# A decoder layer on eight cores: last projections by tile, score biases in TensorE's pauses, and a third subtraction of maxima on TensorE

## Chip, cores and metric

The kernel runs on 8 cores of one Trainium2 chip, each with 4 of the 32 batches (256 tokens, two tiles of 128). The metric is the device time of the slowest core in microseconds.

## What is computed

One decoder layer: a recurrent attention with a fast-weight state, a cross-attention with rotary positions and a softmax, and a mixture of one shared and two of eight routed experts, each behind a layer norm and with a residual. The middle part is where the change acts:

```python
x = x + recurrent_attention(layernorm(x))      # state = retention * state + Gamma * (v k^T); y = (W + state) q; y @ out_w.T
# cross-attention, 16 heads of 8, 64 queries and 64 keys in each batch
q = rope((layernorm(x) @ Wq.T).reshape(b, s, 16, 8))
k = rope((ctx @ Wk.T).reshape(b, s, 16, 8)); v = (ctx @ Wv.T).reshape(b, s, 16, 8)
scores = einsum("bnhd,bmhd->bhnm", q, k) / sqrt(8)
scores = where(mask & causal, scores, -inf)
x = x + einsum("bhnm,bmhd->bnhd", softmax(scores), v).reshape(b, s, 128) @ Wo.T + bo
x = x + experts(layernorm(x))
```

## The kernel before

The work is placed by hand on the engines, each of which runs its instructions in the written order and waits on semaphores. The recurrent attention is cut into four row tiles: VectorE multiplies and scans them, GpSimd (the last half row: VectorE) multiplies the states by q, and TensorE sums the projections of all eight half rows into one bank for each token tile. ScalarE copies that sum out as x1, and from it TensorE makes q (with its layer norm's scale left to the exponential) and x1 transposed, whose statistics VectorE takes. The scores lie in eight banks, one for each token tile and group of four heads, on top of a bias (mask and causal) that TensorE writes first. The softmax goes in five pieces of one or two groups: VectorE takes the row maxima, the maxima are subtracted by TensorE (pieces 0 and 1) or VectorE (2 to 4), ScalarE exponentiates, TensorE transposes, and the transposed pieces are copied out for the product with the values. The experts behind are a long row of TensorE products.

Of the kernel before, what the change touches and what calls it, by code (L numbers as in the profile page):

```python
# [19 lines left out]
NT = TOK // 128  # L20
# [11 lines left out]
NP = len(PIECES)  # L32
LAST_PIECE = [max(n for n in range(NP) if PIECES[n][0] == j) for j in range(NT)]
FOLDED = 3
PE_SHIFTS = (0, 1)
DVE_SHIFTS = tuple(n for n in range(NP) if n not in PE_SHIFTS)
DVE_COPIES = (1,)
ACT_COPIES = tuple(n for n in range(NP) if n not in DVE_COPIES)
# [5 lines left out]

HEBB = [(0, 0, 1), (0, 1, 2), (1, 0, 2), (2, 0, 2), (3, 0, 2)]
SCANS = [(0, 0, 1), (0, 1, 2), (1, 0, 2), (2, 0, 1), (2, 1, 2), (3, 0, 1), (3, 1, 2)]
POOL_READS = [(0, 0, 2), (1, 0, 2), (2, 0, 1), (2, 1, 2), (3, 0, 1)]


def step_of(steps, r, i):  # L50
# [27 lines left out]
def build(nc, a, out):  # L78
    ctx = ExitStack()
    with ctx:  # L80
# [127 lines left out]
        wq_bank = bank[0][:, 0:2 * D]  # L208
        bias_bank = bank[4][:, 256:256 + NT * SEQ].rearrange("q (t m) -> q t m", t=NT)
        attn_bank = [bank[6][:, 0:128], bank[7][:, 0:128]]  # L210
        x1_bank = [bank[6][:, 0:D], bank[7][:, 0:D]]
        qx_bank = [b[:, 0:256].rearrange("q (n d) -> q n d", n=2) for b in (bank[4], bank[5])]
        turn_bank = [bank[0], bank[2], bank[4], bank[6], bank[7]]
        y_bank = [bank[1][:, 384:512], bank[5][:, 384:512]]
        inv_bank = [bank[0][:, 0:128], bank[6][:, 0:128]]
        cross_bank = [bank[1][:, 256:256 + D], bank[5][:, 256:256 + D]]
        gate_bank = bank[0][:, 0:NT * 2 * EXPERTS].rearrange("q (t n e) -> q t n e", t=NT, n=2)
        h1_bank, h3_bank = [bank[6], bank[1]], [bank[7], bank[3]]
# [139 lines left out]
        @block.gpsimd  # L358
        def _(pool):

            pool.memset(zero[:, :], 0.0).then_inc(warm_ready, 1)
            pool.memset(neg_half[:, :], -0.5).then_inc(half_ready, 1)
            pool.memset(all_ones[:, :], 1.0).then_inc(ident_ready, 1)
            pool.wait_ge(ident_ready, 1)
            pool.affine_select(ident, all_ones[:, :], pattern=[[-1, 128]], compare_op=ALU.is_equal, fill=0.0, base=0,
                               channel_multiplier=1).then_inc(ident_ready, 1)
            pool.memset(euler[:, :], float(np.e)).then_inc(half_ready, 1)
            pool.memset(decay[:, :, :, 0:1], 0.0).then_inc(decay_zero, 1)
            pool.memset(vblk.ap(), 0.0).then_inc(vblk_zero, 1)
            pool.wait_ge(half_ready, 2)  # L370

            def inv_std(s, t):

                pool.wait_ge(var_done[s], t + 1)
                pool.tensor_tensor(rstd[s][:, t:t + 1], var_eps[s][:, t:t + 1], neg_half[:, :], ALU.pow).then_inc(rstd_done[s], 1)  # L375

            for t in range(NT):
                inv_std(0, t)


            pool.wait_ge(lam_step, 3)
            for r in range(IP):
                pool.tensor_copy(decay[:, 2 * r:2 * r + 2, :, 1:], decay_rows(r)).then_inc(decay_ready, 1)

            def low_weights(experts):

                for e in experts:
                    pool.wait_ge(w_hi_ready, e + 2)
                    pool.tensor_tensor(w_in_lo[:, e], w_in[:, e], w_in_hi[:, e].bitcast(F32), ALU.subtract).then_inc(w_lo_ready, 1)  # L389


            pool.wait_ge(kq_out, 2)
            for r, i0, i1 in POOL_READS:
                pool.wait_ge(state_done, step_of(SCANS, r, i1 - 1))
                pool.tensor_tensor(prod[:, r, i0:i1], state[:, r, i0:i1], qT[:, :].unsqueeze(1).broadcast_to([128, i1 - i0, TOK]),  # L395
                                   ALU.mult).then_inc(pool_prod_done, 1)

            pool.wait_ge(w_hi_ready, 1)
            pool.tensor_tensor(wg_lo, wg, wg_hi.bitcast(F32), ALU.subtract).then_inc(w_lo_ready, 1)
            low_weights(range(LOW_EARLY))  # L400


            for t in range(NT):
                pool.wait_ge(var_done[1], t + 1)
                pool.tensor_tensor(q_scale[:, t:t + 1], var_eps[1][:, t:t + 1], neg_half[:, :], ALU.pow).then_inc(rstd_done[1], 1)
            for n in range(FOLDED):
                j, g0, g1 = PIECES[n]
                pool.wait_ge(probs_done, n + 1)
                pool.tensor_tensor(fold_2[:, n], probs[:, j, g0:g1, :, 0:SEQ // 2], probs[:, j, g0:g1, :, SEQ // 2:SEQ], ALU.add).then_inc(fold_done, 1)
                pool.wait_ge(fold_done, 2 * n + 1)  # L410
                pool.tensor_tensor(fold_4[:, n], fold_2[:, n, :, :, 0:SEQ // 4], fold_2[:, n, :, :, SEQ // 4:SEQ // 2], ALU.add).then_inc(fold_done, 1)
            pool.wait_ge(inv_widened, NT)
            low_weights(range(LOW_EARLY, LOW_FOLDED))

            for t in range(NT):
                inv_std(2, t)
            low_weights(range(LOW_FOLDED, LOW_NORM))

            pool.wait_ge(neg_logit_done, 1)
            pool.tensor_tensor(gate_e.ap(), euler[:, :].unsqueeze(2).broadcast_to([128, NT, EXPERTS]), neg_logit.ap(), ALU.pow).then_inc(gate_exp, 1)  # L420
            pool.wait_ge(weight_ready, 1)
            low_weights(range(LOW_NORM, LOW_POOL))
# [126 lines left out]
        def _(pe):  # L549
# [53 lines left out]
            def project(r, i):  # L603

                pe.wait_ge(w_gamma_ready, 2 * r + i + 1)
                last = r == IP - 1 and i == 1
                if not last:
                    pe.wait_ge(pool_prod_done, step_of(POOL_READS, r, i))
                for t in range(NT):
                    if last:  # L610
                        pe.wait_ge(prod_done, t + 1)
                    m = mm(attn_bank[t], w_gamma[:, 2 * r + i, :], prod[:, r, i, tile(t)], start=False, stop=last, skip_group_check=True)  # L612
                    if last:
                        m.then_inc(attn_mm, 1)

            for t in range(NT):
                pe.wait_ge(xT_done[0], t + 1)
# [39 lines left out]
            m.then_inc(bias_mm, 1)  # L657
            pe.wait_ge(wq_ready, 1)
            score_bias_under(0)
            for r in range(1, IP):  # L660
                for i in range(2):
                    project(r, i)

            pe.wait_ge(state_done, len(SCANS))
            pe.wait_ge(most_done, 1)

            for t in range(NT):
                pe.wait_ge(xT_done[1], t + 1)
                for n in range(2):
                    m = mm(qx_bank[t][:, n, :], wq_c[:, n, :], xT[1][:, tile(t)], start=True, stop=True, skip_group_check=True)  # L670
                m.then_inc(q_mm, 1)

            for t in range(NT):
                turn(x1_bank[t], xT[1][:, tile(t)], ident).then_inc(x1_turned, 1)
            pe.wait_ge(vblk_done, PAIRS * SIDES)
            for g in range(1, GROUPS):
                score_bias_under(g)

            def score(j):
                if j == 0:  # L680
# [19 lines left out]
                           start=False, stop=True, skip_group_check=True)  # L700
                m.then_inc(pe_shifted, 1)

            def turn_probs(n):
                j, g0, g1 = PIECES[n]
                pe.wait_ge(probs_done, n + 1)
                for g in range(g0, g1):
                    for e in range(SIDES):
                        tr = turn(turn_bank[n][:, tile(SIDES * (g - g0) + e)],  # L708
                                  probs[:, j, g, PAIRS * e:PAIRS * e + PAIRS].rearrange("q p m -> q (p m)"), ident)
                tr.then_inc(probs_turned, 1)  # L710

            def wait_copied(n):

                if n in DVE_COPIES:
                    pe.wait_ge(probsT_by_dve, DVE_COPIES.index(n) + 1)
                else:
                    pe.wait_ge(probsT_done, ACT_COPIES.index(n) + 1)

            def values(pieces):
                for n in pieces:  # L720
# [10 lines left out]
            def spread_inv(j):  # L731

                pe.wait_ge(inv_widened, j + 1)
                wait_copied((0, 3)[j])
                mm(inv_bank[j], inv_wide[:, j].rearrange("q h d -> q (h d)"), ident, start=True, stop=True,  # L735
                   skip_group_check=True).then_inc(inv_spread, 1)

# [10 lines left out]
            cross_residual(0)  # L748
            score(0)

            pe.wait_ge(q_rot, NT)
            for g in range(2):
                score_bias_under(GROUPS + g)
            cross_residual(1)
            pe.wait_ge(stat_done[1], NT)
            for g in range(2, GROUPS):
                score_bias_under(GROUPS + g)
            score(1)
            shift(0)
            shift(1)  # L760
            turn_probs(0)
            turn_probs(1)
            turn_probs(2)
            values((0, 1))
# [4 lines left out]
            values((3, 4))  # L769
            spread_inv(1)  # L770
            cross_out(0)
            keep_busy(BUSY["between_cross"], bank[7])
            cross_out(1)
            keep_busy(BUSY["at_stats"], bank[7])

# [80 lines left out]
        def _(dve):  # L856
# [104 lines left out]
                rotate(t)  # L961


            for t in range(NT):
                dve.wait_ge(x1_turned, t + 1)
                norm_stats(1, t)
            def scale_var(t):

                dve.wait_ge(aggr_done[1], t + 1)
                if t == 0:  # L970
                    dve.wait_ge(poison_eps_ready, 1)
                dve.tensor_scalar(var_eps[1][:, t:t + 1], mean_var[1][:, t, 1:2], float(HD), poison_eps[:, t:t + 1], ALU.mult, ALU.add).then_inc(var_done[1], 1)

            norm_var(1, 0)
            scale_var(0)

            def row_max(n):
                j, g0, g1 = PIECES[n]
# [16 lines left out]
                    dve.tensor_reduce(row_sum[:, j, g0:g1], probs[:, j, g0:g1], AX.X, ALU.add).then_inc(row_sum_done, 1)  # L995

            row_max(0)
            row_max(1)
            norm_var(1, 1)
            row_max(2)  # L1000
            scale_var(1)
            for n in DVE_SHIFTS:
                if n > 2:
                    row_max(n)
                shift(n)

            def invert(j):
# [207 lines left out]
```

## Time and profile before

| | us |
|---|---|
| time, median of 3 (lowest to highest) | 59.92 (59.69 to 60.06) |
| the profiled execution's own time | 59.71 |
| its span on the slowest core, first to last instruction | 58.0 (57.2 to 58.0 over the cores) |
| busy in the span: TensorE products / VectorE / ScalarE / GpSimd | 52.3 / 40.9 / 27.9 / 26.1 |
| busy from 17.3 to 19.6: TensorE / VectorE / ScalarE / GpSimd | 1.81 / 0.52 / 2.02 / 2.30 |
| busy from 19.6 to 22.8 | 3.20 / 3.06 / 1.86 / 0.88 |
| busy from 22.8 to 27.2 | 3.75 / 3.96 / 3.04 / 2.85 |
| busy from 27.2 to 31.0 | 3.80 / 2.93 / 3.43 / 2.46 |

Moments are counted from the start of the span. In the rows PE is TensorE's products, PEld its weight loads, DVE VectorE, ACT ScalarE, POOL GpSimd. L699 is line 699 of the kernel; where a helper holds the instruction, all its uses share the line. A product in f32 shows as two records. The granted TensorE clock is 1.00 in all four stretches.

### The profile page before, as it was taken

To read this page: it belongs to the slowest core of one execution; us is meant where nothing else is said; L and a number is where in the kernel's file an instruction comes from. 1 tells how busy PE (TensorE), PEld (TensorE's weight loads), DVE (VectorE), ACT (ScalarE), POOL (GpSimd) and SP (SyncE) were. 2 spreads that over 40 slices of the span, in tenths; PEclk is the share of its full clock that TensorE was granted. 3 is DMA by queue.
4 is the path that set the end of the run, shared out by engine and by line. 5 is a ranking of instruction groups with operands and counts; after the bars stand their busy time and mean duration, and the time that the engine had idled before them with its cause. 6 is when DMAs were issued, how large, how long until landed. Compare 5 with 4: busy or idle time off the path is not lost.

```text
span 58.0 us, 1273 instructions; the slowest of 8 cores (57.2 to 58.0 us)
## 1 busy us (share of the span) xinstructions
PE 52.3 (90%) x450; PEld 42.4 (73%) x450; DVE 40.9 (71%) x118; ACT 27.9 (48%) x70; POOL 26.1 (45%) x40
## 2 busy tenths in 40 slices
PE   4999999999967999986999599999999999999930
PEld 1334588689956965754784179999999999999920
DVE  0975159999992499987958733499997966743840
ACT  0370343399998980489799944403404214044000
POOL 5715780087969703389556997960170000000000
PEclk9999999999999999999999999999999999999998
DMA  0595999999998400000000000000000000000002
GB/s 0 164 261 82 354 336 298 274 320 356 295 333 316 189 13 12 0 0 6 11 0 0 0 0 0 0 0 0 0 11 0 0 0 0 0 0 0 0 25 65
DMA packets 1896, 5.39 MB, mean 93 GB/s; under 512 B 355, under 2 KB 1123, under 8 KB 1763
## 3 DMA queue, kind: packets, MB, share of 16 engines
q1 hardware_dynamic: 1597, 5.05, 27.9%
q10 hardware_dynamic: 294, 0.28, 2.2%
q8 instruction: 3, 0.05, 0.3%
q14 instruction: 2, 0.02, 0.1%
HBM read 5.20 MB, written 0.13 MB: 92 GB/s over the span
## 4 chain that ended last, share of the span: by engine, by line
PE 69%; DVE 14%; issue 6%; ACT 3%; POOL 2%; DVEq 0%; ACTq 0%
PE banks L784 23%; PE banks L845 14%; PE banks L556 8%; DVE banks L917 5%; DVE state L925 4%; PE banks L699 3%; PE banks L727 3%; ACT probs L508 2%; PE banks L708 2%; PE banks L689 2%; PE banks L573 2%; PE banks L670 2%; PE banks L612 2%; PE banks L646 2%; PE banks L735 1%
## 5 line engine op out<-in xcount | busy, mean ns | idle before, releaser
L546 ACT ACTIVATE silu<-banks 128x512 f32<-128x512 f32 x9 | 5.4, 598 | 14.0 <-PE banks L784 14.0
L784 PE MATMUL banks<-x_hi,w_in_hi 128*128 128x256 f32 x36 | 10.9, 303 | 0.0
L784 PE MATMUL banks<-x_hi,w_in_lo 128*128 128x256 f32 x36 | 10.1, 281 | 0.0
L784 PE MATMUL banks<-x_lo,w_in_hi 128*128 128x256 f32 x36 | 10.0, 282 | 0.0
L1079 DVE TENSOR_TENSOR hid<-banks,silu 128x512 f32<-128x512 f32 (+1 forms) x10 | 6.3, 635 | 5.0 <-ACT silu L546 3.7
L389 POOL TENSOR_TENSOR w_in_lo<-w_in,w_in_hi 128x512 fp32r<-128x512 f32 x6 | 7.6, 1274 | 4.5 <-DVE weight L1125 3.2
L845 PE MATMUL banks<-w,hid 128*128 128x128 f32 x72 | 9.4, 275 | 0.0
L845 PEld LDWEIGHTS banks<-w,hid 128*128 128x128 f32 x72 | 8.8, 191 | 0.0
L784 PEld LDWEIGHTS banks<-x_hi,w_in_hi 128*128 128x128 f32 x36 | 6.8, 189 | 0.1
L784 PEld LDWEIGHTS banks<-x_hi,w_in_lo 128*128 128x128 f32 x36 | 6.8, 189 | 0.0
L784 PEld LDWEIGHTS banks<-x_lo,w_in_hi 128*128 128x128 f32 x36 | 6.7, 188 | 0.0
L556 PE MATMUL banks<-const-float32-0.0,zero 128*128 128x512 bf16 x17 | 6.7, 543 | 0.0
L395 POOL TENSOR_TENSOR prod<-state,qT 128x256 f32<-128x256 f32 (+1 forms) x5 | 4.7, 948 | 4.2 <-ACT qT L451 3.2
L477 ACT ACTIVATE w_in_hi<-w_in 128x512 fp32r<-128x512 f32 x9 | 5.1, 620 | 0.0
L1094 DVE SCALAR_TENSOR_TENSOR x<-banks,weight,x 128x128 f32<-128x128 f32 x16 | 4.9, 344 | 0.2
L612 PE MATMUL banks<-prod,w_gamma 128*128 128x128 f32 x32 | 4.3, 282 | 0.5 <-POOL prod L395 0.5
L612 PEld LDWEIGHTS banks<-prod,w_gamma 128*128 128x128 f32 x32 | 4.0, 191 | 0.9 <-issue 0.7
L925 DVE TENSOR_TENSOR_SCAN state<-decay,banks 128x256 f32<-128x256 f32 (+1 forms) x6 | 4.4, 768 | 0.1
L556 PEld LDWEIGHTS banks<-const-float32-0.0,zero 128*128 128x128 bf16 x17 | 2.1, 129 | 3.2 <-issue 2.5
L375 POOL TENSOR_TENSOR rstd<-var_eps,neg_half 128x1 f32<-128x1 f32 x4 | 2.2, 556 | 2.3 <-DVE var_eps L866 2.2
L708 PE MATMUL banks<-ident,probs 128*128 128x128 f32 x16 | 2.6, 287 | 0.7 <-ACT probs L508 0.7
L420 POOL TENSOR_TENSOR gate_e<-euler,neg_logit 128x16 f32<-128x16 f32 x1 | 2.9, 2907 | 0.4 <-DVE neg_logit L1099 0.4
(138 smaller groups left out, 96.1 us busy)
## 6 DMA issues: line engine op xcount, KB each, us to landing
w_in<-in_w_in SPq DMA_DIRECT2D x3, 768.0 KB, 9.5
w<-in_w SPq DMA_DIRECT2D x1, 1152.0 KB, 15.0
outp<-in_outp SPq DMA_DIRECT2D x1, 704.0 KB, 5.8
kv<-in_kv SPq DMA_DIRECT2D x1, 256.0 KB, 5.3
cross<-in_cross SPq DMA_DIRECT2D x1, 224.0 KB, 6.2
wqkv<-in_wqkv ACTq DMA_DIRECT2D x1, 192.0 KB, 5.5
x<-in_x SPq DMA_DIRECT2D x1, 128.0 KB, 2.4
out<-x SPq DMA_DIRECT2D x2, 64.0 KB, 1.6
```

Of the source, the lines that this page charges most:

```text
L389: pool.tensor_tensor(w_in_lo[:, e], w_in[:, e], w_in_hi[:, e].bitcast(F32), ALU.subtract).then_inc(w_lo_ready, 1)
L395: pool.tensor_tensor(prod[:, r, i0:i1], state[:, r, i0:i1], qT[:, :].unsqueeze(1).broadcast_to([128, i1 - i0, TOK]), ALU.mult).then_inc(po ...
L477: act.activation(w_in_hi[:, e], w_in[:, e], ACT.Copy).then_inc(w_hi_ready, 1)
L546: act.activation(silu[:, e % 2], h1_bank[e % 2].rearrange("q (f n) -> q f n", f=FCH), ACT.Silu).then_inc(silu_done, 1)
L556: mm(dst, zero_bf, zeros, start=True, stop=True, skip_group_check=True)
L612: m = mm(attn_bank[t], w_gamma[:, 2 * r + i, :], prod[:, r, i, tile(t)], start=False, stop=last, skip_group_check=True)
L708: tr = turn(turn_bank[n][:, tile(SIDES * (g - g0) + e)], probs[:, j, g, PAIRS * e:PAIRS * e + PAIRS].rearrange("q p m -> q (p m)"), ident)
L784: return mm(dst[:, TOK * f:TOK * f + TOK], w[:, e, which, 128 * f:128 * f + 128], x_part[:, :], start=start, stop=stop, skip_group_check=True)
L845: m = mm(down_bank[e % 2][t], hid[:, e % 2, f, tile(t)], w2[:, e, f, :], start=(f == 0), stop=(f == FCH - 1), skip_group_check=True)
L925: dve.tensor_tensor_scan(out, decay[:, 2 * r + i0:2 * r + i1].rearrange("q i b n -> q (i b n)"), rows_of(r, i0, i1), 0.0, ALU.mult, ALU.ad ...
L1079: dve.tensor_tensor(hid[:, e % 2, f], h3_bank[e % 2].rearrange("q (f n) -> q f n", f=FCH)[:, f], silu[:, e % 2, f], ALU.mult).then_inc(hid ...
L1094: dve.scalar_tensor_tensor(x[2][:, t, :], down_bank[e % 2][t], share, x[2][:, t, :], ALU.mult, ALU.add).then_inc(added, 1)
```

## The change

- The last half row but one is multiplied by GpSimd in two instructions, one for each token tile, and the last two projections go tile by tile (`project_last`) instead of half row by half row.
- The biases under scores 1, 2 and 5 are written ahead of the last projections, 3 and 4 behind them, 7 between q's two products, 6 ahead of the second tile's scores. q's products and x1's transposes move to other parts of the banks for it.
- VectorE takes the first maximum directly behind the rotations, ahead of x1's statistics.
- TensorE subtracts the maxima of piece 2 as well, ahead of the transposes of piece 1; piece 0's subtraction goes ahead of the second tile's scores.
- The transposed pieces and the spread inverses lie in other banks; pieces 3 and 4 reuse those of 0 and 1.

```diff
DIFF
```

## Rows read from the trace of the kernel before

**Rows 1.** Timeline from 17.3 us, ScalarE and TensorE: start, duration, engine, line, operation.
```profile
17.23 0.89 ACT L483 ACTIVATE km<-k_rope,small 128x256 f32<-128x256 f32 x2
...
18.40 0.62 ACT L488 ACTIVATE xT<-banks,small 128x128 f32<-128x128 f32 x2 [0.28 <-PE banks L612]
...
18.91 1.13 PE L670 MATMUL banks<-xT,wq_c 128*128 128x128 f32 x8 [0.33 <-ACT xT L488]
```

**Rows 2.** Chain that ended last, 20.8 to 27.4 us: start, duration, what.
```profile
20.81 0.62 PE banks L689 x16
...
22.82 1.95 PE banks L699 x8
...
25.91 0.73 ACT probs L508
...
26.68 0.66 PE banks L708 x4
```

**Rows 3.** Timeline from 21.7 us, VectorE: the first two maxima.
```profile
21.70 1.28 DVE L980 TENSOR_REDUCE smax<-banks 128x8 f32<-128x512 f32 x2
```

More of the change, by code:

```diff
@@ L34 @@
 FOLDED = 3
-PE_SHIFTS = (0, 1)
+PE_SHIFTS = (0, 1, 2)
 DVE_SHIFTS = tuple(n for n in range(NP) if n not in PE_SHIFTS)
@@ L46 @@
 SCANS = [(0, 0, 1), (0, 1, 2), (1, 0, 2), (2, 0, 1), (2, 1, 2), (3, 0, 1), (3, 1, 2)]
-POOL_READS = [(0, 0, 2), (1, 0, 2), (2, 0, 1), (2, 1, 2), (3, 0, 1)]
+POOL_READS = [(0, 0, 2), (1, 0, 2), (2, 0, 1), (2, 1, 2)]
 def step_of(steps, r, i):
@@ L210, in build @@
         attn_bank = [bank[6][:, 0:128], bank[7][:, 0:128]]
-        x1_bank = [bank[6][:, 0:D], bank[7][:, 0:D]]
-        qx_bank = [b[:, 0:256].rearrange("q (n d) -> q n d", n=2) for b in (bank[4], bank[5])]
-        turn_bank = [bank[0], bank[2], bank[4], bank[6], bank[7]]
+        x1_bank = [bank[6][:, 256:384], bank[6][:, 384:512]]
+        qx_bank = [b[:, 256:512].rearrange("q (n d) -> q n d", n=2) for b in (bank[4], bank[7])]
+        turn_bank = [bank[0], bank[2], bank[3], bank[0], bank[2]]
+        turn_bank_free = {3: 0, 4: 1}
         y_bank = [bank[1][:, 384:512], bank[5][:, 384:512]]
-        inv_bank = [bank[0][:, 0:128], bank[6][:, 0:128]]
+        inv_bank = [bank[6][:, 0:128], bank[7][:, 0:128]]
         cross_bank = [bank[1][:, 256:256 + D], bank[5][:, 256:256 + D]]
@@ L396, in _ @@
                                    ALU.mult).then_inc(pool_prod_done, 1)
+            pool.wait_ge(state_done, step_of(SCANS, IP - 1, 0))
+            for t in range(NT):
+                pool.tensor_tensor(prod[:, IP - 1, 0, tile(t)], state[:, IP - 1, 0, tile(t)], qT[:, tile(t)], ALU.mult).then_inc(pool_prod_done, 1)
             pool.wait_ge(w_hi_ready, 1)
@@ L605, in project, with project_last @@
                 pe.wait_ge(w_gamma_ready, 2 * r + i + 1)
-                last = r == IP - 1 and i == 1
-                if not last:
-                    pe.wait_ge(pool_prod_done, step_of(POOL_READS, r, i))
+                pe.wait_ge(pool_prod_done, step_of(POOL_READS, r, i))
                 for t in range(NT):
[L610 to L614, printed above, removed]
+                    mm(attn_bank[t], w_gamma[:, 2 * r + i, :], prod[:, r, i, tile(t)], start=False, stop=False, skip_group_check=True)
+            def project_last(t):
+                r = IP - 1
+                pe.wait_ge(w_gamma_ready, HD)
+                pe.wait_ge(pool_prod_done, len(POOL_READS) + t + 1)
+                mm(attn_bank[t], w_gamma[:, 2 * r, :], prod[:, r, 0, tile(t)], start=False, stop=False, skip_group_check=True)
+                pe.wait_ge(prod_done, t + 1)
+                mm(attn_bank[t], w_gamma[:, 2 * r + 1, :], prod[:, r, 1, tile(t)], start=False, stop=True, skip_group_check=True).then_inc(attn_mm, 1)
             for t in range(NT):
@@ L659, in _, with q_product @@
             score_bias_under(0)
-            for r in range(1, IP):
+            for r in range(1, IP - 1):
                 for i in range(2):
                     project(r, i)
-            pe.wait_ge(state_done, len(SCANS))
+            pe.wait_ge(vblk_done, PAIRS * SIDES)
+            score_bias_under(1)
+            pe.wait_ge(state_done, step_of(SCANS, 2, 1))
+            score_bias_under(2)
+            score_bias_under(5)
+            for t in range(NT):
+                project_last(t)
+            score_bias_under(3)
             pe.wait_ge(most_done, 1)
-            for t in range(NT):
+            score_bias_under(4)
+            def q_product(t):
                 pe.wait_ge(xT_done[1], t + 1)
+                if t == 1:
+                    score_bias_under(7)
                 for n in range(2):
-                    m = mm(qx_bank[t][:, n, :], wq_c[:, n, :], xT[1][:, tile(t)], start=True, stop=True, skip_group_check=True)
+                    m = mm(qx_bank[t][:, n, :], wq_c[:, n, :], xT[1][:, tile(t)], start=False, stop=True, skip_group_check=True)
                 m.then_inc(q_mm, 1)
             for t in range(NT):
+                q_product(t)
+            for t in range(NT):
                 turn(x1_bank[t], xT[1][:, tile(t)], ident).then_inc(x1_turned, 1)
-            pe.wait_ge(vblk_done, PAIRS * SIDES)
-            for g in range(1, GROUPS):
-                score_bias_under(g)
             def score(j):
@@ L701, in shift, with wait_copied @@
                 m.then_inc(pe_shifted, 1)
+            def wait_copied(n):
+                if n in DVE_COPIES:
+                    pe.wait_ge(probsT_by_dve, DVE_COPIES.index(n) + 1)
+                else:
+                    pe.wait_ge(probsT_done, ACT_COPIES.index(n) + 1)
             def turn_probs(n):
@@ L705, in turn_probs @@
                 pe.wait_ge(probs_done, n + 1)
+                if n in turn_bank_free:
+                    wait_copied(turn_bank_free[n])
                 for g in range(g0, g1):
@@ L710, in turn_probs @@
                 tr.then_inc(probs_turned, 1)
[L712 to L717, printed above, removed]
             def values(pieces):
@@ L733, in spread_inv @@
                 pe.wait_ge(inv_widened, j + 1)
-                wait_copied((0, 3)[j])
                 mm(inv_bank[j], inv_wide[:, j].rearrange("q h d -> q (h d)"), ident, start=True, stop=True,
@@ L749, in _ @@
             score(0)
-            pe.wait_ge(q_rot, NT)
-            for g in range(2):
-                score_bias_under(GROUPS + g)
             cross_residual(1)
+            shift(0)
             pe.wait_ge(stat_done[1], NT)
-            for g in range(2, GROUPS):
-                score_bias_under(GROUPS + g)
+            score_bias_under(6)
             score(1)
-            shift(0)
             shift(1)
             turn_probs(0)
+            shift(2)
             turn_probs(1)
@@ L771, in _ @@
             cross_out(0)
-            keep_busy(BUSY["between_cross"], bank[7])
+            keep_busy(BUSY["between_cross"], bank[3])
             cross_out(1)
@@ L961, in _ @@
                 rotate(t)
-            for t in range(NT):
-                dve.wait_ge(x1_turned, t + 1)
-                norm_stats(1, t)
             def scale_var(t):
@@ L972, in scale_var @@
                 dve.tensor_scalar(var_eps[1][:, t:t + 1], mean_var[1][:, t, 1:2], float(HD), poison_eps[:, t:t + 1], ALU.mult, ALU.add).then_inc(var_done[1], 1)
-            norm_var(1, 0)
-            scale_var(0)
             def row_max(n):
@@ L997, in _ @@
             row_max(0)
+            dve.wait_ge(x1_turned, NT)
+            for t in range(NT):
+                norm_stats(1, t)
+            norm_var(1, 0)
+            scale_var(0)
             row_max(1)
@@ L1002, in _ @@
             for n in DVE_SHIFTS:
-                if n > 2:
-                    row_max(n)
+                row_max(n)
                 shift(n)
```

## Prediction

> The change acts between the end of the first attention's scans (17.1 us) and the cross-attention's values (27.3 us). From 20.8 us TensorE's instruction order bounds this stretch nearly without a gap: scores, two subtractions, transposes, values, outputs.
>
> Front: the last projections by tile let x1's first copy start once ScalarE is free. ScalarE ends its head masks at 18.12 us and copied at 18.40 [rows 1], so at most 0.28 us comes forward there, however early the projections end. q's products then start at about 18.65. Score biases that move into earlier pauses clear TensorE, so the first scores start near 20.35 instead of 20.81 [rows 2].
>
> Middle: the first maximum no longer waits behind the statistics. It starts when the second rotation ends, about 20.8 us instead of 21.70 [rows 3], takes 0.64, and the first subtraction runs at about 21.55 to 22.53. The gain shrinks after that, since TensorE works in order: bias and second scores 0.11 + 0.62, second subtraction 0.98 (half of 1.95 [rows 2]), first transposes 0.58, and now the third subtraction, another 0.98. It ends at about 25.8. VectorE loses a subtraction of 0.69 us, but that isn't what the third exponential waits for: it starts near 25.85 instead of 25.91, the third transposes near 26.6 instead of 26.68 [rows 2]. The second transposes, now behind the third subtraction, end near 26.3, and VectorE's copy of them lands at about 27.2, just ahead of the values. Behind that, TensorE runs the same work. So almost a microsecond won at the first maximum is spent on 0.98 us more of TensorE; sum about -0.1 us.
>
> It ends slower if the second transposes' copy, pushed behind the third subtraction, becomes the last thing the values wait for while the subtractions also start late: 0.7 us more, 60.6 us.
>
> I forecast 59.8 us, range 59.35 to 60.25; chances: faster by over 1% 0.19, within 1% 0.69, slower by over 1% 0.12.

## The result and the profile after

The core lines of the change (`...` marks what is cut out):

```diff
-PE_SHIFTS = (0, 1)
+PE_SHIFTS = (0, 1, 2)
-POOL_READS = [(0, 0, 2), (1, 0, 2), (2, 0, 1), (2, 1, 2), (3, 0, 1)]
+POOL_READS = [(0, 0, 2), (1, 0, 2), (2, 0, 1), (2, 1, 2)]
...
-        x1_bank = [bank[6][:, 0:D], bank[7][:, 0:D]]
-        qx_bank = [b[:, 0:256].rearrange("q (n d) -> q n d", n=2) for b in (bank[4], bank[5])]
-        turn_bank = [bank[0], bank[2], bank[4], bank[6], bank[7]]
+        x1_bank = [bank[6][:, 256:384], bank[6][:, 384:512]]
+        qx_bank = [b[:, 256:512].rearrange("q (n d) -> q n d", n=2) for b in (bank[4], bank[7])]
+        turn_bank = [bank[0], bank[2], bank[3], bank[0], bank[2]]
+        turn_bank_free = {3: 0, 4: 1}
...
+            pool.wait_ge(state_done, step_of(SCANS, IP - 1, 0))
+            for t in range(NT):
+                pool.tensor_tensor(prod[:, IP - 1, 0, tile(t)], state[:, IP - 1, 0, tile(t)], qT[:, tile(t)], ALU.mult).then_inc(pool_prod_done, 1)
...
+            def project_last(t):
+                r = IP - 1
+                pe.wait_ge(w_gamma_ready, HD)
+                pe.wait_ge(pool_prod_done, len(POOL_READS) + t + 1)
+                mm(attn_bank[t], w_gamma[:, 2 * r, :], prod[:, r, 0, tile(t)], start=False, stop=False, skip_group_check=True)
+                pe.wait_ge(prod_done, t + 1)
+                mm(attn_bank[t], w_gamma[:, 2 * r + 1, :], prod[:, r, 1, tile(t)], start=False, stop=True, skip_group_check=True).then_inc(attn_mm, 1)
...
+            score_bias_under(1)
+            pe.wait_ge(state_done, step_of(SCANS, 2, 1))
+            score_bias_under(2)
+            score_bias_under(5)
+            for t in range(NT):
+                project_last(t)
+            score_bias_under(3)
             pe.wait_ge(most_done, 1)
...
+            score_bias_under(4)
...
             cross_residual(0)
             score(0)
-            pe.wait_ge(q_rot, NT)
-            for g in range(2):
-                score_bias_under(GROUPS + g)
             cross_residual(1)
+            shift(0)
             pe.wait_ge(stat_done[1], NT)
-            for g in range(2, GROUPS):
-                score_bias_under(GROUPS + g)
+            score_bias_under(6)
             score(1)
-            shift(0)
             shift(1)
             turn_probs(0)
+            shift(2)
             turn_probs(1)
...
             row_max(0)
+            dve.wait_ge(x1_turned, NT)
+            for t in range(NT):
+                norm_stats(1, t)
+            norm_var(1, 0)
+            scale_var(0)
             row_max(1)
...
             for n in DVE_SHIFTS:
-                if n > 2:
-                    row_max(n)
+                row_max(n)
                 shift(n)
```

The changed kernel takes 61.59 us (61.34 to 61.79), the kernel before beside it 59.9: ratio 1.0275, interval 1.0232 to 1.0317. It is slower by 1.7 us, where about 0.1 us less was forecast.

Each execution has its time and the spans of its cores. The four of the changed kernel took 61.79, 61.55, 61.64 and 61.34 us at longest spans of 58.4, 58.7, 58.3 and 58.3. The time less the longest span is 2.85 to 3.4 us. In the kernel before it is 59.71 - 58.0 = 1.7 us. So of the 1.7 us lost, some 0.3 to 0.4 lie inside the span and about 1.4 outside it. Executions in which some cores had a lower granted clock (mostly 0.84 to 0.95; some of the first runs below, and all of the last three with the kernel before beside them) serve for the time less the longest span alone.

The page of the changed kernel, its first lines and its queues that fetch instructions:

```profile
span 58.4 us, 1280 instructions; the slowest of 8 cores (57.6 to 58.4 us)
...
PE 53.2 (91%) x453; PEld 43.3 (74%) x454; DVE 40.6 (70%) x117; ACT 28.1 (48%) x70; POOL 26.2 (45%) x41
...
q8 instruction: 3, 0.05, 0.3%
q14 instruction: 2, 0.02, 0.1%
```

The page of the kernel before, for comparison:

```profile
PE 52.3 (90%) x450; PEld 42.4 (73%) x450; DVE 40.9 (71%) x118; ACT 27.9 (48%) x70; POOL 26.1 (45%) x40
...
q8 instruction: 3, 0.05, 0.3%
```

The DMA view of the changed kernel from the span's end to 64.8 us (the second row is the rate in 40 slices of 0.16 us):

```profile
core 6 of [0, 1, 2, 3, 4, 5, 6, 7], span 58.4 us
...
GB/s 0 0 0 0 0 0 0 0 0 0 0 0 0 0 102 0 0 0 0 0 0 0 0 0 0 0 0 0 0 0 0 0 0 0 0 0 0 0 0 0
DMA packets 1, 0.02 MB, mean 3 GB/s; under 512 B 0, under 2 KB 0, under 8 KB 0
...
q8 instruction: 1, 0.02, 1.4%
```

A fourth block of 16 KB is fetched about 2.3 us behind the span (slice 14 begins at 60.64 us) and takes 1.4% of 16 engines for 6.4 us, that is 1.4 us. It shows on six of the eight cores, on each 2.3 us behind that core's span, and takes 0.9 to 1.4 us. The same view of the kernel before, from 58.0 to 64.4 us:

```profile
core 5 of [0, 1, 2, 3, 4, 5, 6, 7], span 58.0 us
...
DMA packets 0, 0.00 MB, mean 0 GB/s; under 512 B 0, under 2 KB 0, under 8 KB 0
```

Inside the span, the timeline's rows that answer to [rows 1]:

```profile
18.25 0.66 ACT L492 ACTIVATE xT<-banks,small 128x128 f32<-128x128 f32 x2
...
18.68 0.71 PE L689 MATMUL banks<-xT,wq_c 128*128 128x128 f32 x4
```

The chain that ended last, answering to [rows 2] (L707 scores, L717 subtractions, L735 transposes, L747 values):

```profile
20.47 0.72 PE banks L707 x16
21.19 0.02 issue
21.22 0.70 DVE smax L991
21.92 0.14 issue
22.05 1.10 PE banks L717 x4
23.16 0.11 PE banks L653
23.27 0.62 PE banks L707 x16
23.89 1.06 PE banks L717 x4
24.95 0.44 PE banks L735 x4
25.39 0.88 PE banks L717 x4
...
26.36 0.70 ACT probs L512
...
27.10 0.66 PE banks L735 x4
27.75 0.58 PE banks L747 x32
```

The timeline of VectorE, answering to [rows 3]: the first and the third maximum.

```profile
21.22 0.69 DVE L991 TENSOR_REDUCE smax<-banks 128x8 f32<-128x512 f32 x1 [0.23 <-PE banks L707]
...
23.95 0.69 DVE L991 TENSOR_REDUCE smax<-banks 128x8 f32<-128x512 f32 x1 [0.63 <-PE banks L707]
```

Of the chain before, beside [rows 2], the second scores and the first values:

```profile
22.20 0.62 PE banks L689 x16
...
27.34 0.17 PE banks L727
```

The first scores start 0.34 us earlier (20.47, before 20.81). From there to the values it takes 27.75 - 20.47 = 7.28 us, before 27.34 - 20.81 = 6.53. So 0.75 us are lost in the middle and 0.41 in all on this pair of cores; the middle of the eight spans rises from 57.7 to 58.0 us.

### The profile page after: what moved, and what is told of

Read it like the earlier page. It is cut to its first block, busy times and chain, and to the rows that moved or that the text cites. A ratio compares the mean times of both kernels' runs of the same rounds, so it can differ in the third digit from the quotient of the medians.

```text
span 58.4 us, 1280 instructions; the slowest of 8 cores (57.6 to 58.4 us)
## 1 busy us (share of the span) xinstructions
PE 53.2 (91%) x453; PEld 43.3 (74%) x454; DVE 40.6 (70%) x117; ACT 28.1 (48%) x70; POOL 26.2 (45%) x41
## 4 chain that ended last, share of the span: by engine, by line
PE 85%; DVE 5%; ACT 2%; issue 2%; POOL 1%; ACTq 0%
PE banks L801 23%; PE banks L862 14%; PE banks L560 8%; PE banks L717 5%; PE banks L612 5%; PE banks L602 3%; PE banks L747 3%; PE banks L735 3%; PE banks L707 2%; PE banks L577 2%; PE banks L689 2%; PE banks L594 2%; PE banks L653 2%; PE banks L755 1%; PE banks L572 1%
## 5 line engine op out<-in xcount | busy, mean ns | idle before, releaser
L396 POOL TENSOR_TENSOR prod<-state,qT 128x512 f32<-128x512 f32 (+1 forms) x4 | 4.0, 1003 | 3.5 <-ACT qT L455 3.0
L717 PE MATMUL banks<-smax,neg_ident 128*128 128x256 f32 x12 | 3.3, 394 | 0.5 <-DVE smax L991 0.5
L512 ACT ACTIVATE probs<-banks,q_scale 128x512 f32<-128x512 f32 x3 | 2.1, 687 | 3.1 <-POOL q_scale L409 1.9
L991 DVE TENSOR_REDUCE smax<-banks 128x8 f32<-128x512 f32 (+1 forms) x5 | 2.9, 579 | 0.9 <-PE banks L707 0.9
L612 PE MATMUL banks<-prod,w_gamma 128*128 128x128 f32 x24 | 3.2, 281 | 0.0
```

Of the source, the lines that this page charges most:

```text
L717: m = mm(bank[GROUPS * j + g][:, 0:PER_GROUP * SEQ], neg_ident[:, :], smax[:, j, g].unsqueeze(2).broadcast_to([128, PER_GROUP, SEQ]), star ...
```

## Experiments

**Eight TensorE instructions more in the kernel before** (a_before_split).

```diff
-            keep_busy(WARM_UP, bank[7])
+            keep_busy(WARM_UP - 4, bank[7])
+            for n in range(8):
+                mm(bank[7][:, 0:256], zero_bf, zeros[:, 0:256], start=True, stop=True, skip_group_check=True)
```

> The kernel before, with four of TensorE's eleven warm-up products of 512 columns each written as two of 256: the same columns, 8 TensorE instructions more (4 weight loads, 4 products), as many as the third subtraction adds. Theory (length of TensorE's instruction stream): the stream now ends in one more 16 KB instruction block, which is fetched behind the last instruction of the span, as in the changed kernel; the span stays at 57.9 to 58.0 us, the time rises by 1.2 to 1.4 us to about 61.2, and the trace shows one packet of the instruction queue behind the span. Rival (the order of work that the change made causes the time outside the span): nothing of that order is here, so the time stays at 59.9 and no packet appears.

Measured: 60.19, 60.67 and 60.80 us, ratio 1.017 (1.0084 to 1.0255), longest spans 58.0 to 58.2 as before. A fourth execution, not in the ratio, took 61.53 us at full clock on all cores, with a longest span of 58.4. The time less the span was 2.0, 2.7, 2.7 and 3.1 us, beside 1.67 to 1.98 (median 1.72) in the kernel before. The execution with a trace was the one at 2.0, and it shows no packet behind the span on any core, against the expectation. So eight instructions without any of the new order bring time outside the span, in three of four executions and by between 1.0 and 1.4 us; that a packet was behind the span in these three isn't shown.

**Eight TensorE instructions fewer in the changed kernel** (b_fewer_waits). Waits go that an earlier wait of TensorE already covers; the trace then has 37 wait instructions of TensorE instead of 45. The other places, not shown here, are of the same kind: further waits for the context's load, the transposed normalised tiles, the negated identity, the gamma weights and the scans.

```diff
-                pe.wait_ge(ident_ready, 2)
+                if (s, t) == (0, 0):
+                    pe.wait_ge(ident_ready, 2)
...
-                if n in turn_bank_free:
-                    wait_copied(turn_bank_free[n])
```

> The changed kernel, without eight waits of TensorE that an earlier wait of the same engine already covers: the same work in the same order, 8 TensorE instructions fewer, so the stream is as long as that of the kernel before. Theory (length of the stream): no packet of the instruction queue behind the span, and 1.2 to 1.4 us of the time go away: 60.2 to 60.4 us at an unchanged span of 58.3 to 58.4, which leaves what the new order costs inside the span, 0.3 to 0.5 us. Rival (order of work): 61.6 us as the changed kernel, since the order is the same.

Measured: 59.94 to 60.63 us in eight executions, ratio 1.0076 (1.0033 to 1.0120); time less span 1.9 to 2.1 us in all ten; no packet behind the span:

```profile
core 0 of [0, 1, 2, 3, 4, 5, 6, 7], span 58.7 us
...
DMA packets 0, 0.00 MB, mean 0 GB/s; under 512 B 0, under 2 KB 0, under 8 KB 0
```

That is the DMA view from 58.7 to 65.1 us; the other seven cores show none either. The same work in the same order takes 1.0275 - 1.0076 = 0.020 of the time less, 1.2 us, with eight wait instructions gone. The order of work is ruled out as the cause of that part. From the first scores to the values it still takes 28.09 - 20.81 = 7.28 us.

**The third subtraction back on VectorE** (c_third_on_dve).

```diff
-PE_SHIFTS = (0, 1, 2)
+PE_SHIFTS = (0, 1)
...
-            shift(2)
...
             for n in DVE_SHIFTS:
-                row_max(n)
+                if n > 2:
+                    row_max(n)
                 shift(n)
```

> The changed kernel with the third subtraction back on VectorE, in its old place ahead of the fourth maximum; all else of the change stays. TensorE's stream is 9 instructions shorter than that of the changed kernel. Theory (length of the stream): no packet behind the span, the time falls by at least 1.2 us, to between 59.9 and 60.3. Inside the span: if TensorE's 0.88 to 0.98 us for the third subtraction set the third exponential (26.36 us), the exponential now starts when ScalarE has copied the first transposes, near 26.2, and the span ends 0.1 to 0.2 us earlier than with the third subtraction on TensorE, at about 58.1 to 58.2; if the late first maximum (21.22 us, behind the first scores) is what costs, most of the 0.4 us of the span stays. Rival (order of work causes the time outside the span): only what the third subtraction moved goes, and 1 us of time outside the span stays with the rest of the new order, 61 us or more.

Measured: 60.26 to 60.43 us in four executions, ratio 1.0070 (1.0038 to 1.0103), three of them a little above the 59.9 to 60.3 expected; a fifth, not in the ratio, took 61.32 with one core's span at 59.3. The time less span is 1.9 to 2.0 in all five, and no packet is behind the span on any core. The time is that of the run with fewer waits, so inside the span it makes no measurable difference here which engine makes the third subtraction. The chain shows why: VectorE's copy of the second transposes (L1051) now ends last ahead of the values.

```profile
20.53 0.72 PE banks L707 x16
...
21.28 0.70 DVE smax L990
...
22.12 1.10 PE banks L717 x4
23.22 0.11 PE banks L653
23.33 0.66 PE banks L707 x16
24.02 0.69 DVE smax L990
24.71 0.12 DVE var_eps L985
24.83 0.60 DVE probs L995
...
27.01 0.61 DVE probsT L1051
...
27.75 0.65 PE banks L747 x32
```

The way from the first scores to the values is 27.75 - 20.53 = 7.22 us, as long as with the subtraction on TensorE. What both kernels share is the second scores, 2.80 us behind the first (23.33 - 20.53 here, 23.27 - 20.47 with the subtraction on TensorE), where the kernel before had 22.20 - 20.81 = 1.39.

**Another eight instructions in the changed kernel** (d_after_split): the edit of the first run, in the changed kernel.

> The changed kernel with four warm-up products written as two of 256 columns each: another 8 TensorE instructions, 16 more than in the kernel before. Theory (a step at a block's end): the time stays at 61.5 to 61.8 us, one packet behind the span as in the changed kernel, since the same block is fetched once. Rival (a price for each instruction, 1.3 us for 8): another 1.3 us, 62.9 us.

Measured: 60.97 us in the one execution, half a microsecond below the range expected, time less span 2.3 us; six cores show the fourth packet, one of them while TensorE still ran. So there is no price for each instruction: eight more cost nothing further. The core whose fetch ends last is not the one with the longest span (58.7 us on core 5); its DMA view from 60.3 to 62.3 us has slices of 0.05 us:

```profile
core 2 of [0, 1, 2, 3, 4, 5, 6, 7], span 58.2 us
...
GB/s 0 0 328 0 0 0 0 0 0 0 0 0 0 0 0 0 0 0 0 0 0 0 0 0 0 0 0 0 0 0 0 0 0 0 0 0 0 0 0 0
...
q8 instruction: 1, 0.02, 2.7%
```

The fetch starts at 60.41 us and ends at 61.29.

**The changed kernel again, beside the two runs that follow** (e_after_again), with no edit.

> The changed kernel unaltered, on the same chip as the two runs beside it, to measure the time outside the span (time less the longest span) in the same place. Both theories: 61.3 to 61.8 us, time less span 2.8 to 3.4 us against 1.7 in the kernel before, and one packet of the instruction queue behind the span on most cores.

Measured: time less span 2.4 to 3.1 us (median 2.5) in nine executions, the kernel before beside it 1.67 to 1.98 (median 1.8); the fourth packet behind the span on six cores. A second chip shows the same, somewhat smaller: most executions lie below the 2.8 to 3.4 us expected.

The traces show why the size varies. In three traced executions a packet behind the span ends late. The end of the fetch that ended last, counted from its own core's start, was 62.10 us in the changed kernel, 61.29 with eight instructions more, and 63.46 here; the time of the execution was 61.79, 60.97 and 63.15. It is 0.3 us less each time, though these fetches began 2.3, 2.2 and 1.8 us behind their core's span and took 1.41, 0.88 and 0.92 us. So the end of the execution follows the end of the last fetch; where the 0.3 us come from isn't shown.

**66 idle instructions more in the changed kernel** (f_after_more_waits). Two such waits go into one instruction.

```diff
-            keep_busy(WARM_UP, bank[7])
+            for n in range(WARM_UP):
+                keep_busy(1, bank[7])
+                if n < 11:
+                    for _ in range(12):
+                        pe.wait_ge(warm_ready, 1)
```

> The changed kernel with 66 more TensorE instructions that do nothing: waits on a semaphore that has long come, 6 behind each of the eleven warm-up products, in time that TensorE spends on the product before. Theory (where the block's end falls): with 66 instructions more the last block of instructions is asked for while the experts still run, so its fetch shows inside the span, at about 50 to 56 us, and nobody waits for it at the end: time less span falls back from about 3.1 to 1.7 to 2.1 us, and the time falls to 60.1 to 60.5 us although the stream is longer. Rival (each further TensorE instruction costs time outside the span): 8 cost 1.3 us, so 66 more cost far over 5 us. Rival (the new order of work costs it): as the changed kernel, 61.3 to 61.8 us.

Measured: time less span 1.95 to 2.01 us in all six executions. The forecast of the time itself missed: the waits were not free, the spans of the cores at full clock rose by 4 us (about 62.4 against 58). About half of that is in the warm-up, whose eleven products with the waits took 6.88 us instead of 4.87. The products just behind it then ran longer too (four of 128x128 took 1.06 us instead of 0.61); why isn't shown, and behind about 13 us the loss stays as it is. The page now counts the fourth packet inside the span, and the DMA view from 54 to 58 us shows when (slices of 0.1 us, so at 56.7):

```profile
q8 instruction: 4, 0.07, 0.4%
```

```profile
GB/s 0 0 0 0 0 0 0 0 0 0 0 0 0 0 0 0 0 0 0 0 0 0 0 0 0 0 0 164 0 0 0 0 0 0 0 0 0 0 0 0
```

It shows inside the span on all eight cores, and none behind it. Here a longer stream of TensorE has less time outside the span: its last block is fetched 7.7 us before this core's span ends. TensorE had then started 941 to 955 (by core) of its some 1021 recorded instructions (waits included); the kernels with 946 or 947 (the kernel before, the run with fewer waits, the one with the third subtraction on VectorE) fetch no fourth block, and of those with 955 some cores do and some don't. This also shows that q8 carries TensorE's instructions, as nothing else was added and the fetch came earlier.

**Eight idle instructions more in the kernel before** (g_before_eight_waits): the same loop with two waits, which go into one instruction, behind each of the first eight products.

> The kernel before with 8 more TensorE instructions that do nothing, waits on a semaphore that has long come, one behind each of the first eight warm-up products. Theory (length of the stream): the span stays at 57.9 to 58.2 us, time less span rises from 1.7 to between 2.5 and 3.1 us, the time is 60.6 to 61.2 us. Rival (the order of the changed kernel): no change, 59.9 us.

Measured: time less span 1.94, 2.55, 1.89, 2.20, 1.92 and 2.85 us, against a median of 1.8 before. Three of six pay, three don't. The forecast of 2.5 to 3.1 held for two. In the traced execution (1.89) one core of eight shows the packet; its fetch ends at 62.54 us, too early to set the 63.09 us of that execution.

## Why the prediction was wrong

**Main cause: a fetch of instructions behind the kernel's last instruction.** The prediction worked out only what happens inside the profile's span, from the first to the last instruction, and put any change of the time outside it at nothing without a reason. That is the step that failed most. Of the 1.7 us by which the changed kernel is slower, about 1.4 lie outside: its time less its longest span (over the eight cores) is 2.85 to 3.4 us, before it was 1.7. The third subtraction adds two products to TensorE's program, which stand in the trace as eight more records (450 products and 450 weight loads became 454 of each, one of the products missing from the slowest core's trace). With these eight, one more 16 KB block of instructions is fetched on six of the eight cores, about 2.3 us after the core's span has ended. The fetch takes 0.9 to 1.4 us, on the slowest core 1.4, and none of the kernel's work runs beside it:

```profile
q8 instruction: 1, 0.02, 1.4%
```

That row of the instruction queue (one packet, 0.02 MB, 1.4% of 16 engines) is from the 6.4 us behind the span of the changed kernel; before, that stretch holds no packet. Two edits that leave the work and its order as they are show that it is the moment of this fetch and not the new order. With waits taken out that earlier waits of TensorE already cover, eight instructions, the same order of work took 60.2 us, 1.0076 of the time before (1.0033 to 1.0120), the packet was gone and the time less span fell to 1.9 to 2.1 us. With 66 idle instructions added, the same block was fetched at 56.7 us, inside the span, and the time less span was 1.95 to 2.01 us against 2.4 to 3.1 without them on the same chip. The moments agree as well: in the three traced executions where such a fetch ends late (the changed kernel on two chips, and once with eight instructions more), the time is 0.3 us less than the end of the last fetch, counted from its core's start (61.79 against 62.10, 63.15 against 63.46, 60.97 against 61.29). In the last of these the fetch is on a core whose span is 0.5 us shorter than the longest.

The Trainium skill's page "Runtime: NRT & Kernel Launch", section "Instruction fetch mechanics", says that instruction memory is refilled in 16 KiB blocks of 256 instructions, the next one while the current one runs, and that crossing a block's end is mostly hidden. The trace agrees on the size (0.02 MB in one packet). For a block fetched behind the span the measurement differs from "mostly hidden": with eight wait instructions fewer and no such fetch the kernel was 1.2 us faster.

**What stays open here.** Eight instructions added to the kernel before cost time outside the span too, but not in each execution (time less span 2.0, 2.7, 2.7 and 3.1 us as split products; 1.9 to 2.85 as idle waits). No execution of the higher kind has a trace, so why an equal number of instructions brings the fetch more surely in the changed kernel isn't settled, nor why it starts between 1.0 and 2.4 us behind the span. Without the packet the changed kernel still has 1.95 us outside the span instead of 1.72; no run explains these 0.2 us.

**The front, right within 0.15 us.** That ScalarE's head masks bound the copy of x1 (the residual stream behind the first attention), so that at most 0.28 us comes forward there, held: the masks ended at 18.22 us and the copy started at 18.25 instead of 18.40. The first scores started at 20.47, forecast 20.35, before 20.81.

**The first maximum, the step that failed inside the span.** VectorE's first row maximum was to start when the second rotation ends, at 20.8 us. The rotation's last instruction ended at 20.98, but the maximum started only at 21.22 and waited for TensorE's first scores:

```profile
21.22 0.69 DVE L991 TENSOR_REDUCE smax<-banks 128x8 f32<-128x512 f32 x1 [0.23 <-PE banks L707]
```

From the start of the scores to the maximum that waits for their first half it took 0.75 us; the prediction left 0.45 between the two and did not count this wait. The second tile has the same 0.75 (23.20 to 23.95). The maximum then took 0.69 instead of 0.64 and the hand-over to TensorE 0.14. So TensorE's first subtraction of maxima started at 22.05 us and not at 21.55, and these 0.5 us went through unchanged into the sum that ends at the third transposes: the third exponential started at 26.36, forecast 25.85, the third transposes at 27.10, forecast 26.6. No other term of that sum was off by more than 0.15 us. Against the kernel before, the third transposes came 0.42 us later instead of 0.08 earlier, on the slowest core of each.

**That the gain is spent again, right; how much, wrong; on what, only in part.** The prediction had 0.9 us won at the first maximum and nearly all of it spent on the third subtraction's 0.98 us of TensorE. Won at the maximum were 0.48 us (21.22 instead of 21.70), the subtraction took 0.88, and more was spent than won. With that subtraction put back on VectorE the kernel took 60.4 us, 1.0070 of the time before, within the noise the same as with it on TensorE and the waits removed; VectorE's chain then ended last, and from the first scores to the values it took 7.22 us against 7.28 and, before the change, 6.53. What both have in common is that the second scores stand behind the first maximum and the first subtraction and start 2.80 us behind the first scores, before 1.39, and that the third maximum waits 0.63 us for them. That this order is what costs the 0.7 us is read from the chains; it was not undone in a run, so it is not shown.

**The way to a slower result that was named** (the copy of the second transposes becomes the last thing the values wait for) did not set the end: that copy ended at 27.42 us and the values started at 27.68, right behind the third transposes. Only with the third subtraction back on VectorE did that copy come last.

## What to carry to other kernels

Compare the time with the span, and not only the spans: when an edit adds or drops instructions, look at the instruction queue's packets behind the span before looking for the loss in the order of work. Waits that an earlier wait of the same engine covers can be dropped, and here they paid for the products that were added. Work that is put in order ahead of the next tile's scores can delay all that hangs on these, however early it lets the first piece go; in this kernel that is read from the chains alone.

## What was not expected of the hardware

A fetch of 16 KB of TensorE's instructions behind the span took 0.9 to 1.4 us, the execution ended with it, and the kernel's time was 1.2 us shorter without it. A longer program can have the smaller loss: with 66 TensorE instructions more, the time outside the span fell from about 2.5 to 2.0 us. Idle waits are not free: 66 instructions of them (two waits each) between the warm-up products lengthened the warm-up by 2.0 us, and the span by about 4, since the products behind it ran longer for a while.
